# Linear attention: denominators alternated with attention products, conserved sums with projections

### What is the reference?

```python
q = jax.nn.sigmoid(proj(Wq, bq))
k = jax.nn.sigmoid(proj(Wk, bk))
v = proj(Wv, bv)
sink_incoming = 1.0 / jnp.einsum('nhld,nhd->nhl', q + EPS, k.sum(axis=2) + EPS)
source_outgoing = 1.0 / jnp.einsum('nhld,nhd->nhl', k + EPS, q.sum(axis=2) + EPS)
conserved_sink = jnp.einsum('nhld,nhd->nhl', q + EPS, (k * source_outgoing[..., None]).sum(axis=2) + EPS)
conserved_source = jnp.einsum('nhld,nhd->nhl', k + EPS, (q * sink_incoming[..., None]).sum(axis=2) + EPS)
conserved_source = jnp.clip(conserved_source, -1.0, 1.0)
sink_allocation = jax.nn.sigmoid(conserved_sink * (float(l) / float(s)))
source_competition = jax.nn.softmax(conserved_source, axis=-1) * float(s)
kv = jnp.einsum('nhld,nhlm->nhdm', k, v * source_competition[..., None])
out = jnp.einsum('nhld,nhdm->nhlm', q * sink_incoming[..., None], kv)
out = out * sink_allocation[..., None]
...
return out @ Wo.T + bo
```

### Which lines change?

The steps of TensorE are cut into pieces of one or two products. Each quarter of the denominators (two products) is followed by one product of attend, and each quarter of the conserved sums by one quarter of the next unit's projection (two products). So the turn of y, which stood between the conserved sums and the projection, now stands behind both. The waits stand ahead of the first piece of each step, the signals behind the last (for the projection, behind each half, as before). The order of the other steps, and of the other engines, is unchanged.

```diff
--- before.py
+++ after.py
@@ -1687,14 +1687,15 @@
                             last = nc.tensor.transpose(X[0][:, o:o + T], x_3[:, k, two, c * P:(c + 1) * P], ident[:T, :T])
                     last.then_inc(x_turned, 1)
 
-                def project(b):
-                    pe.wait_ge(xT_ready, at(b, 1, 1))
-                    pe.wait_ge(th_ready, at(later(b, -1), 2 * KC, 2 * KC))
-                    for half in range(KC):
-                        for j in (2 * half, 2 * half + 1):
-                            for c in range(KC):
-                                last = nc.tensor.matmul(X[1 + half][:, (j % 2) * W2T:(j % 2 + 1) * W2T], wqk[:, c, j * P:(j + 1) * P], xT[:, c, :],
-                                                        start=(c == 0), stop=(c == KC - 1))
+                def project(b, j):
+                    half = j // 2
+                    if j == 0:
+                        pe.wait_ge(xT_ready, at(b, 1, 1))
+                        pe.wait_ge(th_ready, at(later(b, -1), 2 * KC, 2 * KC))
+                    for c in range(KC):
+                        last = nc.tensor.matmul(X[1 + half][:, (j % 2) * W2T:(j % 2 + 1) * W2T], wqk[:, c, j * P:(j + 1) * P], xT[:, c, :],
+                                                start=(c == 0), stop=(c == KC - 1))
+                    if j % 2:
                         last.then_inc(qk_done, 1)
 
                 def values(b):
...
+                def against(b, n, column, weights):
+                    k = b[1] % 2
+                    two, j = divmod(n, 2 * KC)
+                    o = column + two * 2 * HEADS + j * HC8
+                    return nc.tensor.matmul(X[5][:T, o:o + HC8], qke[:, k, j, two * T:(two + 1) * T], weights[:, (j + KC) % (2 * KC), two, :],
+                                            start=True, stop=True)
+
+                def denominators(b, first):
+                    if first == 0:
+                        pe.wait_ge(wt1_ready, at(b, 1, 1))
+                        pe.wait_ge(qke_ready, at(b, 1, 1))
+                        pe.wait_ge(rec_ready, at(later(b, -1), 1, 1))
+                    for n in range(first, first + KC):
+                        last = against(b, n, DEN, wt1)
+                    if first == 3 * KC:
+                        last.then_inc(den_done, 1)
...
+                def attend(b, n):
+                    k = b[1] % 2
+                    two, c = divmod(n, KC)
+                    if n == 0:
+                        pe.wait_ge(kv_ready, at(b, 1, 1))
+                        pe.wait_ge(r_ready, at(later(b, -1), 1, 1))
+                    last = nc.tensor.matmul(X[7][:T, n * P:(n + 1) * P], qk[:, k, c, two * T:(two + 1) * T], kv[:, two, c, :], start=True, stop=True)
+                    if n == 2 * KC - 1:
+                        last.then_inc(attended, 1)
+
+                def conserved(b, first):
+                    if first == 0:
+                        pe.wait_ge(wt2_ready, at(b, 1, 1))
+                    for n in range(first, first + KC):
+                        last = against(b, n, CONS, wt2)
+                    if first == 3 * KC:
+                        last.then_inc(cons_done, 1)
...
@@ -1787,29 +1795,34 @@
                     last.then_inc(o_done, 1)
 
                 def body(b, has):
-                    if has(0):
-                        denominators(b)
-                    if has(-1):
-                        attend(later(b, -1))
-                    if has(0):
-                        weighted_sums(b)
-                    if has(1):
+                    now, prev, coming = has(0), has(-1), has(1)
+                    for n in range(4):
+                        if now:
+                            denominators(b, KC * n)
+                        if prev:
+                            attend(later(b, -1), n)
+                    if now:
+                        for n in range(8):
+                            weighted_sums(b, n)
+                    if coming:
                         turn_rows(later(b, 1))
-                    if has(0):
-                        conserved(b)
-                    if has(-1):
+                    for n in range(4):
+                        if now:
+                            conserved(b, KC * n)
+                        if coming:
+                            project(later(b, 1), n)
+                    if prev:
                         turn_y(later(b, -1))
-                    if has(1):
-                        project(later(b, 1))
-                    if has(0):
+                    if now:
                         sum_exponentials(b)
-                    if has(-1):
+                    if prev:
                         project_out(later(b, -1))
-                    if has(1):
+                    if coming:
                         values(later(b, 1))
-                    if has(0):
-                        keys_values(b)
-                    if has(1):
+                    if now:
+                        for n in range(4):
+                            keys_values(b, n)
+                    if coming:
                         turn_qk(later(b, 1), 0)
                         turn_qk(later(b, 1), 1)
 
```

More of the change, by code:

```diff
@@ L1716, in turn_qk @@
                     last.then_inc(qk_turned, 1)
-                def against(b, column, weights):
+                def against(b, n, column, weights):
                     k = b[1] % 2
[L1720 to L1733, removed]
-                    k = b[1] % 2
[L1735 to L1742, removed]
@@ L1744, in conserved @@
-                def conserved(b):
-                    pe.wait_ge(wt2_ready, at(b, 1, 1))
-                    against(b, CONS, wt2).then_inc(cons_done, 1)
+                    two, j = divmod(n, 2 * KC)
[11 more added lines that the diff above has]
+                        last.then_inc(den_done, 1)
@@ new lines, in keys_values @@
+                def keys_values(b, n):
+                    k = b[1] % 2
+                    two, c = divmod(n, KC)
+                    if n == 0:
+                        pe.wait_ge(vc_ready, at(b, 1, 1))
+                        pe.wait_ge(yT_ready, at(later(b, -1), 1, 1))
+                    last = nc.tensor.matmul(X[6][:, n * P:(n + 1) * P], tok[:, k, two, D + c * P:D + (c + 1) * P], v[:, k, two, c * P:(c + 1) * P],
+                                            start=True, stop=True)
+                    if n == 2 * KC - 1:
+                        last.then_inc(kv_done, 1)
@@ new lines, in weighted_sums @@
+                def weighted_sums(b, n):
+                    k = b[1] % 2
+                    if n == 0:
+                        pe.wait_ge(inv_ready, at(b, 1, 1))
+                        pe.wait_ge(tok_ready, at(b, 2, 2))
+                    j, two = divmod(n, 2)
+                    o = AB + n * HC8
+                    last = nc.tensor.matmul(X[5][:, o:o + HC8], tok[:, k, two, j * P:(j + 1) * P], inv[:, k, two, j * HC8:(j + 1) * HC8],
+                                            start=True, stop=True)
+                    if n == 4 * KC - 1:
+                        last.then_inc(ab_done, 1)
@@ L1750, in sum_exponentials @@
                     nc.tensor.matmul(X[5][:T, ESUM:ESUM + 2 * HEADS], ones[:], wide(ecs[:]), start=True, stop=True).then_inc(esummed, 1)
[L1752 to L1771, removed]
                 def turn_y(b):
```

### What did one profiled run look like?

How to read it: one execution, slowest core, us unless ns; L and a number is a source line. 1 busy time by engine, 2 the same in 40 slices (tenths; PEclk the granted TensorE clock), 3 DMA queues, 4 the chain that set the end, 5 groups by cost and what they waited for, 6 DMA issues and landing times. The chain is left out here.

```text
span 2659.2 us, 57570 instructions
## 1 busy us (share of the span) xinstructions
PE 2160.8 (81%) x20310; PEld 1654.5 (62%) x20310; DVE 1482.5 (56%) x3386; ACT 977.6 (37%) x1929; POOL 966.1 (36%) x948
## 2 busy tenths in 40 slices
PE   6999987999966666598589996699999999995464
PEld 4666655878856565365379995466666666663232
DVE  1444441222245454233245554589999999983898
ACT  1444432333311011133234432244444444442697
POOL 0111112212214545222354540255555555552243
PEclk9999998999977778698778777799999999996666
DMA  2100106535311111577342321111001001001111
GB/s 62 31 28 28 32 25 238 180 132 197 108 58 38 32 35 30 174 234 217 103 122 83 90 59 29 55 31 30 29 31 31 31 31 31 31 11 46 49 59 45
DMA packets 155043, 193.04 MB, mean 73 GB/s; under 512 B 28357, under 2 KB 141256, under 8 KB 154967
## 3 DMA queue, kind: packets, MB, share of 16 engines
q1 hardware_dynamic: 144695, 189.42, 22.6%
q0 software_dynamic: 10272, 2.62, 0.5%
HBM read 141.14 MB, written 77.51 MB: 82 GB/s over the span
## 5 line engine op out<-in xcount | busy, mean ns | idle before, releaser
L2444 ACT ACTIVATE xa_prob<-xa_A 121x1600 f32<-121x1600 f32 x96 | 144.5, 1505 | 301.6 <-PE xa_A L2324 301.6
L2514 POOL TENSOR_TENSOR xa_prob<-xa_prob,xa_exp_bias 121x1600 f32<-121x1600 f32 x64 | 228.6, 3572 | 38.4 <-ACT xa_prob L2444 38.4
L2614 DVE TENSOR_REDUCE xa_kq<-xa_A 100x4 f32<-100x1444 f32 x128 | 211.6, 1653 | 20.0 <-PE xa_A L2297 19.8
L1149 POOL DMA_INDIRECT slot_rows<-rt_x_again,rt_slot_u x150 | 149.0, 993 | 172.9 <-DVE rt_x_again L1267 104.0
L2594 DVE TENSOR_SCALAR xa_rows_n<-xa_rows_t,xa_mv,xa_rstd 121x256 f32<-121x256 f32 x128 | 142.4, 1172 | 2.4 <-POOL xa_rstd L2531 2.4
L2324 PEld LDWEIGHTS xa_A<-xa_q2T,xa_kqT 17*121 17x121 f32 x3072 | 93.0, 184 | 56.7 <-DVE xa_kq L2614 35.9
L883 DVE TENSOR_REDUCE xs_smax<-xs_B 100x8 f32<-100x360 f32 x32 | 17.1, 533 | 189.8 <-PE xs_B L779 189.8
L1381 POOL DMA_INDIRECT contrib<-ex_y,ex_place_u x64 | 62.4, 976 | 160.7 <-ACT ex_y L1433 142.0
L2297 PE MATMUL xa_A<-xa_kqT 16*100 16x361 f32 x1024 | 112.4, 507 | 10.2 <-ACT xa_prob L2444 6.9
L2324 PE MATMUL xa_A<-xa_q2T,xa_kqT 17*121 17x100 f32 x3072 | 108.4, 278 | 14.0 <-DVE xa_kq L2614 13.4
L568 DVE TENSOR_REDUCE sa_kq<-sa_A 100x16 f32<-100x1600 f32 x32 | 58.4, 1826 | 102.8 <-PE sa_A L329 102.8
(11 more groups left out here) (344 smaller groups left out, 5542.1 us busy)
## 6 DMA issues: line engine op xcount, KB each, us to landing
ex_w<-in_w13T SPq DMA_DIRECT2D x64, 352.0 KB
contrib<-xs_zero SPq DMA_DIRECT2D x25, 768.0 KB
la_rows<-contrib SPq DMA_DIRECT2D x16, 1200.0 KB
xs_ctxT<-in_ctxT SPq DMA_DIRECT2D x32, 512.0 KB
xa_rows_t<-in_ctx SPq DMA_DIRECT2D x96, 121.0 KB
ex_w<-in_w2T SPq DMA_DIRECT2D x64, 176.0 KB
slot_rows<-xs_zero SPq DMA_DIRECT2D x16, 544.0 KB
ex_x_t<-slot_rows SPq DMA_DIRECT2D x64, 136.0 KB, 2.3
```

What stands on the lines that cost most here:

```text
L1149: nc.gpsimd.indirect_dma_start(slot_rows, bass.IndirectOffsetOnAxis(slot_u[:, k, n:n + 1], 0), x_again[:, k, :], None, bounds_check=SLOTS ...
L2444: nc.scalar.activation(prob[:, n, :].rearrange("p (h a) -> p h a", h=HPG), A[:ROWS, :, 0:G * T], ACT.Exp, scale=EXP_SCALE).then_inc(exp_re ...
L2514: nc.gpsimd.tensor_tensor(chunk, chunk, exp_bias[:, n, :].unsqueeze(1).to_broadcast([ROWS, HEADS, T]), ALU.mult).then_inc(biased, 1)
L2614: nc.vector.tensor_reduce(kq[:T, k, NCH, 4 * j:4 * j + 4, DH:DH + 1].rearrange("p h o -> p (h o)"), A[:T, :, 0:src_len], axis=AXIS_X, op=A ...
```

### What were the times without the change?

| | before |
|---|---|
| median of 3 runs | 2665.54 us (2664.4 to 2672.21) |
| the profiled execution's own time | 2661.01 us |
| its span | 2659.2 us |
| mean granted TensorE clock | 0.874 |
| TensorE matmuls busy | 2160.8 us, 81% |
| VectorE busy | 1482.5 us, 56% |
| ScalarE busy | 977.6 us, 37% |
| GpSimd busy | 966.1 us, 36% |

### Faster or slower?

The kernel now needs 2.3% more time.

The changed kernel takes 2724.37 us (median of 9 runs, 2712.71 to 2731.94) against 2661.3 us for the kernel before (10 runs): ratio 1.0228, 95% interval [1.0206, 1.0251]. It is 2.3% slower, 63 us between the medians.

What follows compares the result with a forecast made beforehand. The prediction took TensorE's order as the bound: 2.2 us a unit of stalls against 1.1 us from the clock, so 1.1 us a unit, over 15.5 units +17 us, giving 2682 us, range 2662 to 2704.

Steps and rivals of the forecast that it cites:

- TensorE's order sets the pace: Linear-attention stage: TensorE is never idle in the steady part, a unit takes 17.7 us, and its order bounds the kernel.
- mixing saves nothing by itself: TensorE: no matmul added or removed; each product costs its weight load or columns whatever its neighbour, so mixing saves little directly.
- the waits: TensorE stalls from later readiness: 0.6 us at project_out, 1.0 at attend, 0.6 at the weighted sums; 2.2 us a unit.
- The term for attend: Attend, after the first quarter of the denominators, is wanted before masked kv is ready: a stall of 1.0 us a unit.
- The step that failed: Attend wanted at about 1512.2 us, masked kv ending at 1512.92 before the change and about 0.7 us later after it.
- the clock: Conserved sums and project, at 0.50: dense project between the sums should raise it sooner, worth about 1.1 us a unit.

### Why the change made the kernel slower, and where the prediction went wrong

**The cause.** The change made the linear-attention stage 4.6 us a unit longer (17.7 to 22.3 us, 16 units); only 1.1 us of that is idle time of TensorE. The other 3.5 us comes from the clock: TensorE's time at the lower level rose from 7.4 to 14.7 us a unit, and there its work takes about twice as long. The clock fell sooner (an instruction of the weighted sums took 318 ns instead of 265) and came back later (one of the output projection 590 ns instead of 386). There are two parts, and within their intervals they add up to the measured 2.3% (ratio 1.0228 [1.0206, 1.0251]):

- *Alternating denominators and attend: 1.5%.* Alone it took 1.0149 of the time before. The cost comes from two waits that it makes: the first attend is wanted before VectorE has masked kv, and the inverse waits until three attends have run with the last denominators. With attend begun after three quarters of the denominators, TensorE's idle time fell from 10.0 to 1.4 us of 200 and the ratio to 1.0036 [1.0019, 1.0054]. With nothing alternated but the same two waits made longer (attend block ahead of the denominators) the ratio was 1.0175. In both kernels that wait, the unit grew by about twice the wait: by 2.4 us for 1.0 us idle, by 3.5 us for 1.8 us. What it costs beyond itself is the clock, 0.74 instead of 0.79, and it is lost where the clock falls: an instruction of the weighted sums took 265 ns before, 315 and 354 ns in these two kernels, and 286 ns with attend begun later.
- *Alternating conserved sums and projection: 0.7%.* Alone, 1.0070 [1.0041, 1.0099]. Before, the eight projection products ran back to back, and the clock was back at 1.00 for the last 0.8 us of the 4.8 us that they took in the turn looked at. In most turns of the changed kernel they ran at 0.50 to the last, and the clock came back only at the end of the output projection; in the shortest turns it came back inside the mixture. The mean of an output projection instruction follows the cut: 386 ns before, 467 ns with this half of the change alone, 389 ns with only the turn of y late. With the projection put back in one block inside the changed kernel, and the conserved sums and y still as late, the ratio went from 1.0228 to 1.0155, the mean clock from 0.67 to 0.80 and the instruction to 389 ns, while TensorE waited more, not less.

The late turn of y, the third thing that the change moved, costs nothing that can be measured: alone 0.9984 [0.9962, 1.0006].

**Right: TensorE's order sets the pace, and mixing saves nothing by itself.** Before, in a turn in which nearly all of it ran at clock 0.50, the blocks took 2.72 us (conserved sums) and 5.58 us (projection), 8.3 us; at the same clock the alternated form took 8.2 us, four times a conserved quarter and a projection quarter at 2.05 us from one to the next.

The Trainium skill, in "TensorE: Matmul & The Clock Gate", section "LDWEIGHTS (loading the stationary operand)", says that a weight load takes its number of columns over 1.2 GHz, whatever the rows; for 100 columns that is an estimate of 83 ns. The trace is near that at the upper clock: the 16 loads of the denominators and the products behind them took 1.50 us, 94 ns a load. At the lower clock it was 170 ns (2.72 us for the 16 of the conserved sums), and there the measurement decides.

**Right in kind, too large: the waits.** The prediction put 2.2 us of idle time on a unit, at the output projection, attend and the weighted sums. All three appeared, with 1.1 us in all, together with a short one ahead of the projection. The term for attend was the worst, 1.0 us forecast and 0.6 us in two turns out of the nine or so of the stretch: with TensorE itself slower, kv was in time in most turns. With the clock higher, at 0.80, and denominators and attend still alternated, that wait came in 10 turns and took 5.6 us of the 200. The step that failed was to take TensorE's own schedule as fixed while working out VectorE's.

**Wrong: the clock.** The prediction said that dense projection between the conserved sums would lift the clock sooner, worth 1.1 us a unit. It had the sign wrong; the clock cost 3.5 us a unit. The reasoning took the sparse stretch (eight-column products) to be what needs filling, and did not ask what the same cut does to the dense stretch, the block of 200-column products. The projection was the run in which the clock came back before, and the change spread it over 8.2 us with weight loads for eight-column products in between. The prediction also took the clock to be low for the whole 4.82 us of the projection, where the last 0.8 us ran at 1.00. And it priced the waits at their own length and nothing more, while the unit grew by about twice the wait.

The error in this one term, 1.1 us gained against 3.5 us lost, outweighs the error in the waits; so the time came out at 2724 us, above the range of 2662 to 2704 us that the prediction gave.

The Trainium skill, in "TensorE: Matmul & The Clock Gate", section "What's actually happening", says that "the default state is throttled, and activity releases the throttle". The traces agree in so far as the clock of the kernel before came back while the wide products of the projection ran (0.50 to 1505.5 us, 1.00 from 1505.7 us). The same page, in "Why this matters for your kernels", advises against idle gaps between bursts of matmuls. The kernel before had no such gap (200.00 of 200 us busy) and its clock was still at 0.50 for 42% of the time; in the turn looked at it fell between 1498.5 and 1499.5 us, with TensorE busy throughout, behind attend and the eight-column products of the weighted sums.

**What stays open.** The order with attend after three quarters still costs 0.36%: 0.7 us a unit, of which 0.1 us is idle time. Its mean clock of 0.77 gives 8.5 us a unit at the lower level instead of 7.4, by the same estimate 0.5 us; why the clock is lower was not followed up. With the projection in one block inside the changed kernel, the idle time and the clock together explain about 1.6 of the 2.3 us by which a unit is longer than before. The two halves of the change make the units of their profiled executions 2.9 us longer in sum, and together 4.6 us: part of that is the choice of executions (the first half's was 5 us below its median, the changed kernel's 7 us above), and whether the halves also strengthen each other is not shown. What decides from turn to turn where the clock falls and comes back was not looked at; turns of one kernel differ, as 19.9 and 23.9 us after. Each clock of the stage is that of one execution. In the alternated conserved sums the signal for the clip also comes late. With that signal as late or later but the projection in one block the ratio went from 1.0228 to 1.0155, so the late signal is not what the cut costs there; and TensorE's idle time is the same with and without it where denominators and attend are blocks (7.5 and 7.9 us of 200).

### What carries over to other kernels?

Where the granted clock moves between its two levels inside a loop, find the run of matmuls in which it comes back, and be slow to cut that run up: here cutting it cost 0.7%. A product should not be pulled ahead of its operand to fill a gap: waits ahead of attend and of the weighted sums cost about twice their length here. With only the turn of y late, TensorE waited 0.7 us a unit, 0.5 us of it ahead of the output projection, and no time was lost; that this is because of where the wait stands is not shown, as the same edit also brings the projection forward. Compare the clock by stretch of both traces, not only the idle time, since TensorE was 95% busy in the changed stage and 3.5 us a unit were lost inside that. Look at more than one turn.

### What did the runs show of the hardware that was not expected?

- TensorE fully busy in the record (200.00 of 200 us) ran at a mean granted clock of 0.79, and the level fell from 1.00 (1495.5 to 1497 us) to 0.50 (1499.5 to 1501 us) without any idle time before it, behind the denominators, attend and the weighted sums.
- Two kernels with the same idle share, 192.10 and 192.50 us busy of 200, had clocks of 0.86 and 0.82 and units of 17.3 and 18.2 us, in one profiled execution each, and medians of 2658.02 and 2680.05 us. They run the same products and differ only in whether conserved sums and projection alternate.
- The kernel with the turn of y behind the projection waits 0.7 us a unit more than the kernel before and is not slower, 0.9984 [0.9962, 1.0006], with the clock at 0.86 instead of 0.79 in the profiled executions.
- Waits of at most 1.3 us went with a clock that fell sooner: with attend ahead of the denominators, 17.0 us idle of 200, the mean clock was 0.74 against 0.79 without a wait.
